# Register work fused in the expert loop, one block instead of two, and a new order of the routing steps, in a graph-attention and mixture-of-experts kernel

## The chip, the cores and the metric

The kernel runs on one core of a Trainium2 chip. The metric is the device time of one execution in microseconds (us): the median of three runs. One further execution was taken by the hardware profiler, and all rows below come from it.

## The reference, cut to what matters

64 graphs of 128 nodes with 128 features. A layer norm feeds two attention layers of 4 heads over the graph's own adjacency; input and both layers' results go through an output product, and the sum is added to x. A second layer norm feeds a feed-forward part in which each node (a "token" below) is sent to its best 2 of 8 experts.

```python
scores = jnp.einsum('bqhd,bkhd->bhqk', q, k) * scale
scores = jnp.where(adj_mask[:, None, :, :], scores, NEG_INF)
attn = jax.nn.softmax(scores, axis=-1)
out = jnp.einsum('bhqk,bkhd->bqhd', attn, v).reshape(B, N, Hd)
...
gate_scores = x @ Wg + bg
_, idx = jax.lax.top_k(gate_scores, K)
mask = jax.nn.one_hot(idx, E, dtype=x.dtype).sum(axis=-2)
h = jax.nn.gelu(jnp.einsum('td,edh->teh', xf, W1) + b1[None], approximate=False)
y = jnp.einsum('teh,ehd->ted', h, W2) + b2[None]
out = jnp.einsum('ted,te->td', y, mf)
```

## The kernel before, in words

Every fp32 product is made of three 16-bit products (high by high, high by low, low by high). So each result in PSUM is read twice: ScalarE (ACT) writes the rounded high half, VectorE (DVE) subtracts it and writes the low half.

**The attention part.** Two graphs form a unit; there are 32 units. All units are in flight together: the program is a row of steps i, and each kind of work has a lag, so that at step i it treats unit i minus lag. What stands in a step, and in which sequence, is written out by hand for each engine (`ORDER` for TensorE (PE), `ACT_ORDER`, `DVE_ORDER`, `POOL_ORDER`, `SP_ORDER`, lines 32 to 44), and each engine runs its own list strictly in sequence. The scores of a unit fill two PSUM banks bS0 and bS1 (`score`, L955). `maxima` (L788) takes the row maxima of one bank in one instruction, two in all; `exps` (L656) makes eight exponentials; `turn_probs` (L997) transposes the eight results into banks bT0 and bT1; `probs_hi` (L625) and `probs_lo` (L755) write high and low halves, one bank an instruction; `weigh` (L1005) multiplies by v. This happens for layer 0 and layer 1 of different units in each step. The attention result of a unit is added to x by `residual` (L813), which also makes the statistics of the second layer norm (`mv`).

**The routing.** It treats two units (four graphs) together, so it occurs in every other step (`PAIRED`). In the even steps i, GpSimd (POOL) makes the inverse root from `mv` (`root_again`, L494; signals `root_set`), ACT normalises and writes the high half (`high_normalised`, L674, lines 680 and 684), POOL writes the low half (`low_normalised`, L521, line 525), and SyncE (SP) starts four transposing DMAs into `x2T` (`turn_normalised`, L373, line 379). In the next, odd step PE makes the gate scores from `x2T` (`gate`, L1040), and DVE picks the two experts (`choose`, L842, lines 850 to 869), then the maxima of layer 0 (`maxima`) and the low half of h0T (L772) follow on DVE. In the even step after that PE makes the ranks (`ranks`, L1051), ACT copies them (`rk`, L691), and POOL works out the slots (`book`, L528, lines 540 to 564, some 24 small instructions). In the odd step that follows DVE reads the slot of each token (`slots_of`), and POOL writes the four graphs' rows to their slots in DRAM (`scatter`, L566, line 578).

**The expert part.** It is a second `nc.Block`, which starts when all engines have left the first. The slots are sorted by pair of experts, so each of the 91 tiles of 128 slots has one pair. Per tile: SP loads the transposed rows (L1129) and, for four tiles at once, the rows themselves (L1135); PE does 12 matmuls (`first`, L1204, recorded at L294), ACT four GELUs with a bias (L1161), DVE splits the result (L1176, L1178), PE does 14 matmuls two tiles later (`second`, L1220: L1225 and L1238), DVE adds the residual rows (L1189), POOL scatters to the output (L1145). The numbers of the pair lie in one packed word for four tiles; PE and ACT load it into a register every fourth tile (`word_of`, L1093, line 1096) and work out every address from it with register instructions (ISA and REGISTER_ALU in the orders below; FUSED_REGOPS and ALU_OP in the trace), close before the matmul that uses it.

## Time and profile before

| what | us |
|---|---|
| median of 3 runs (lowest, highest) | 873.25 (872.61, 873.3) |
| profiled execution, device time | 871.58 |
| its span, first to last instruction | 869.8 |
| PE busy in the span | 649.3 (75%) |
| DVE busy | 553.6 (64%) |
| ACT busy | 466.4 (54%) |
| POOL busy | 419.8 (48%) |

The 1.8 us between device time and span lie outside of what the profile shows. Busy time counts neither register nor semaphore instructions: an engine whose sequencer is busy with these looks idle, and the profile calls such idle time "issue". PEld is TensorE's weight load, and names that end in q (PEldq, SPq) are what an engine's queue did.

### The profile page before, as it was taken

The page shows a single profiled execution, that of the slowest core. Times are in us where ns is not written, and L with a number is a line of the kernel's source. Part 1 is how long each engine was busy: PE and PEld are TensorE (multiplying, and loading weights), DVE is VectorE, ACT ScalarE, POOL GpSimd, SP SyncE. Part 2 cuts the span into 40 slices and gives each one's busy share as a digit, 9 for nine tenths or more (in the row PEclk, how much of TensorE's full clock was granted, in tenths as well). Part 3 has the DMA queues.
Part 4 walks back from the last instruction along what each step waited for, and adds up shares of the span by engine and source line. Part 5 has one row for each costly group of instructions (what it writes and reads, how often), then busy time and mean ns, then how long its engine had stood idle before and what let it go on. Part 6 is the DMA issues. An engine that isn't in the chain of part 4 may idle for free. (4 is left out here: it accounts for less than half of the span.)

```text
span 869.8 us, 24743 instructions
## 1 busy us (share of the span) xinstructions
PE 649.3 (75%) x8271; PEld 497.3 (57%) x8271; DVE 553.6 (64%) x1603; ACT 466.4 (54%) x1413; POOL 419.8 (48%) x862
## 2 busy tenths in 40 slices
PE   2887778778778778778787875008888888888884
PEld 1675557566657657666666664006666566666562
DVE  5798778878878778788787685104444444444442
ACT  4686667568567567657766763104333334334331
POOL 3317276675574575475476446642333333333332
PEclk8898779889899899979989897558999999999997
DMA  8977011110111110110110011103322223222210
GB/s 228 285 256 226 10 45 21 39 46 20 40 45 20 40 47 19 39 52 15 39 52 16 25 40 39 37 31 83 73 67 68 62 70 71 69 67 57 44 42 1
DMA packets 95447, 55.34 MB, mean 64 GB/s; under 512 B 49226, under 2 KB 91629, under 8 KB 95330
## 3 DMA queue, kind: packets, MB, share of 16 engines
q1 hardware_dynamic: 77138, 27.76, 13.9%
q0 software_dynamic: 5984, 13.13, 4.6%
q10 hardware_dynamic: 12208, 12.87, 4.5%
q8 instruction: 75, 1.23, 0.6%
q14 instruction: 42, 0.34, 0.1%
HBM read 17.78 MB, written 27.55 MB: 52 GB/s over the span
## 5 line engine op out<-in xcount | busy, mean ns | idle before, releaser
L661 ACT ACTIVATE pr<-bS,nmax 128x128 f32<-128x128 f32 x512 | 138.9, 382 | 111.6 <-DVE nmax L791 111.5
L1145 POOL DMA_INDIRECT out<-ysum,rows x91 | 89.9, 988 | 193.1 <-DVE ysum L1189 190.2
L1176 DVE CAST hg_hi<-hg 128x512 f16<-128x512 f32 x91 | 45.0, 494 | 141.4 <-ACT hg L1161 129.7
L791 DVE TENSOR_REDUCE nmax<-bS 128x4 f32<-128x512 f32 x128 | 82.1, 683 | 9.0 <-PE bS L973 8.4
L1002 PE MATMUL bT<-ident,pr 128*128 128x128 f32 x512 | 75.5, 294 | 4.0 <-ACT pr L661 4.0
L578 POOL DMA_INDIRECT slots<-pay,slot x64 | 64.4, 1007 | 21.2 <-issue 18.7
L1002 PEld LDWEIGHTS bT<-ident,pr 128*128 128x128 f32 x512 | 64.0, 155 | 6.2 <-ACT pr L661 6.2
L1178 DVE TENSOR_TENSOR hg_lo<-hg,hg_hi 128x512 f16<-128x512 f32 x91 | 63.0, 692 | 3.1
L1161 ACT ACTIVATE hg<-bQ,b_pair 128x128 f32<-128x128 f32 x124 | 35.3, 368 | 54.5 <-PE bQ L294 54.5
L1161 ACT ACTIVATE hg<-bV,b_pair 128x128 f32<-128x128 f32 x120 | 34.3, 369 | 53.2 <-PE bV L294 53.2
L1161 ACT ACTIVATE hg<-bO,b_pair 128x128 f32<-128x128 f32 x120 | 34.2, 368 | 53.2 <-PE bO L294 52.8
L294 PE MATMUL bQ<-xrT,w_hi 128*128 128x128 f16 x248 | 33.2, 226 | 37.6 <-DMA xrT<-slots 25.6
L973 PE MATMUL bS<-k1T,q1T 32*128 32x128 f16 x768 | 35.9, 217 | 28.1 <-ACT k1T L649 17.8
L525 POOL TENSOR_TENSOR pay<-xn,pay 128x512 f16<-128x512 f32 x16 | 18.4, 1153 | 75.2 <-ACT pay L684 75.2
L779 DVE SCALAR_TENSOR_TENSOR q1T<-bO,bcols,q1T 128x256 f16<-128x256 f32 x32 | 15.4, 482 | 60.8 <-ACT q1T L649 60.8
L973 PEld LDWEIGHTS bS<-k1T,q1T 32*128 32x128 f16 x768 | 23.7, 93 | 50.1 <-ACT q1T L649 24.8
L944 PE MATMUL bO<-h0T,wa_hi 128*128 128x256 f16 x32 | 10.2, 318 | 54.0 <-DVE h0T L772 54.0
L505 POOL TENSOR_SCALAR ve<-mv 128x4 f32<-128x4 f32 x16 | 3.7, 233 | 89.2 <-DVE mv L836 89.2
L758 DVE TENSOR_TENSOR pr0T_lo<-bT,pr0T_hi 128x512 f16<-128x512 f32 x64 | 41.5, 683 | 6.0 <-ACT pr0T_hi L629 5.7
L294 PE MATMUL bV<-wa_hi,xT 128*128 128x128 f16 x256 | 44.5, 248 | 0.0
L294 PEld LDWEIGHTS bQ<-xrT,w_hi 128*128 x248 | 14.3, 98 | 50.8 <-issue 46.3
L294 PE MATMUL bV<-xrT,w_hi 128*128 128x128 f16 x240 | 32.2, 226 | 13.1 <-ACT hg L1161 6.8
(258 smaller groups left out, 2493.1 us busy)
## 6 DMA issues: line engine op xcount, KB each, us to landing
slots<-blank ACTq DMA_DIRECT2D x5, 1496.0 KB, 6.2
rows<-slots SPq DMA_DIRECT2D x22, 264.0 KB
slots<-blank ACTq DMA_DIRECT2D x3, 1632.0 KB, 10.9
adj<-in_adj SPq DMA_DIRECT2D x32, 128.0 KB, 2.2
xs<-in_x SPq DMA_DIRECT2D x7, 512.0 KB, 7.3
xrT<-slots SPq DMA_TRANSPOSE x91, 2.6
out<-ysum,rows POOLq DMA_INDIRECT x91, 2.3
staged<-in_L_ffn_W SPq DMA_DIRECT2D x1, 1024.0 KB
```

What stands on the lines that cost most here:

```text
L294: last = nc.tensor.matmul(dst, a, b, start=(m == 0), stop=(m == len(terms) - 1))
L525: nc.gpsimd.tensor_tensor(pay_part(k, 1), xn2[:, :, :], pay_part(k, 0), ALU.subtract).then_inc(lo2_set, 1)
L578: nc.gpsimd.indirect_dma_start(slots[:, :], bass.IndirectOffsetOnAxis(slot[j % 2][:, b:b + 1], 0), pay[j % PAYS][:, b, :], None).then_inc( ...
L661: last = nc.scalar.activation(pr[l][r][:, j, a, :], bS[j][:, a * T:(a + 1) * T], ACT.Exp, bias=nmax[l][r][:, j, a:a + 1])
L758: nc.vector.tensor_tensor(prT_lo[l][r][:, j, :, :].rearrange("p a b -> p (a b)"), bT[j][:, :], prT_hi[l][r][:, j, :, :].rearrange("p a b - ...
L791: nc.vector.tensor_reduce(nmax[l][r][:, j, :], bS[j][:, :].rearrange("p (a k) -> p a k", k=T), axis=AX.X, op=ALU.max, negate=True).then_in ...
L973: last = nc.tensor.matmul(bS[j][:, a * T:(a + 1) * T], qT[l][r][hs, qh, ts], kT[l][r][hs, kh, ts], start=False, stop=(qh, kh) == (1, 0) an ...
L1002: last = nc.tensor.transpose(bT[j][:, a * T:(a + 1) * T], pr[l][r][:, j, a, :], ident[:, :])
L1145: nc.gpsimd.indirect_dma_start(flat, bass.IndirectOffsetOnAxis(rows[i // SET % SETS][:, i % SET, D:D + 1].bitcast(U32), 0), ysum[k][:, :], ...
L1161: last = nc.scalar.activation(hg[i % 2][:, c, :], bH[i % 3][:, c * SLOTS:(c + 1) * SLOTS], ACT.Gelu, bias=b1_codes[:, bass.ds(k, 1), c:c + ...
L1176: nc.vector.tensor_copy(hg_hi[i % HIDDEN][:, :, :], hg[i % 2][:, :, :]).then_inc(H_hi, 1)
L1178: nc.vector.tensor_tensor(hg_lo[i % HIDDEN][:, :, :].rearrange("p c t -> p (c t)"), hg[i % 2][:, :, :].rearrange("p c t -> p (c t)"), hg_h ...
```

## The change

- **Register work of the expert loop.** All addresses of an expert follow from one number: the weights' four 16-bit parts and the b2 rows of an expert lie in one row of a tensor `experts`. PE works out the addresses of `first` in two fused register instructions ahead of its wait, and those of `second` in two more. The separate register instructions between the matmuls are gone. The numbers of four tiles are loaded as eight registers by one instruction (`numbers`) instead of one packed word. ACT's bias comes straight from `bcols`; the table `b1_pair` and the POOL copies that made it (`pair_biases`) are gone.
- **One block.** The expert part stands behind the attention part in the same block. PE waits for the last reader of each bank. Several of the expert part's buffers lie in `staged`, where the fp32 weights were.
- **Two banks an instruction.** `maxima`, `probs_hi` and `probs_lo` each treat both banks in one instruction of 1024 columns, behind both fills. The semaphores `S_max`, `T_hi` and `T_empty` are single.
- **Order.** On ACT, `high_normalised` is split: the four normalising instructions (`norm2`) stand ahead of `scores0`, the high half (`high2`) behind `rows_h1`. On POOL, `book` stands ahead of `low2` and no longer behind it.
- The two expert numbers go into the slot rows (`ab`, two buffers) within `book`, instead of their code in `root_again` and at the last `scatter`.

```diff
-PAIRED = ("gate", "ranks", "root2", "high2", "low2", "slots", "scatter")
+PAIRED = ("gate", "ranks", "root2", "norm2", "high2", "low2", "slots", "book", "scatter")
...
-ACT_ORDER = (("rows_x", 0), ("scores1", 2), ("qkv0", 0), ("probs1", 2), ("rows_h0", 1), ("scores0", 0), ("ranks", 5),
-             ("high2", 3), ("qkv1", 1), ("rows_h1", 2), ("probs0", 0))
+ACT_ORDER = (("rows_x", 0), ("scores1", 2), ("qkv0", 0), ("probs1", 2), ("rows_h0", 1), ("norm2", 3), ("scores0", 0),
+             ("ranks", 5), ("qkv1", 1), ("rows_h1", 2), ("high2", 3), ("probs0", 0))
...
-POOL_ORDER = (("rows_x", -1), ("root2", 3), ("low2", 3), ("ranks", 5), ("scatter", 6))
+POOL_ORDER = (("rows_x", -1), ("root2", 3), ("book", 5), ("low2", 3), ("scatter", 6))
...
+        experts = sb("experts", [P, E, EXPERT_BYTES], U8)
...
+        def numbers(eng, held, i):
+            if i % PACK == 0:
+                at = packed[0:1, i:i + PACK, :].rearrange("p a b -> p (a b)")
+                _, held["loaded"] = nc.values_load_multi_w_load_instructions(
+                    at, engines=[eng], min_val=0, max_val=E - 1,
...
+            return held["loaded"][2 * (i % PACK):2 * (i % PACK) + 2]
...
+                    pool.wait_ge(code_set, j + 1)
+                    nc.gpsimd.tensor_copy(pay[j % PAYS][:, :, EXPERT:EXPERT + 2], ab[j % 2][:, :, :])
                     pool.wait_ge(empty[BANK["ranks"]], n("ranks", u) + 1)
...
-                        nc.scalar.activation(prT_hi[l][r][:, j, :, :].rearrange("p a b -> p (a b)"), bT[j][:, :],
-                                             ACT.Copy).then_inc(T_hi[j], 1)
+                    nc.scalar.activation(prT_hi[l][r][:, :, :, :].rearrange("p j a b -> p (j a b)"), both_T[:, :],
+                                         ACT.Copy).then_inc(T_hi, 1)
...
+                    act.wait_ge(S_max, n(f"scores{l}", u) + 1)
                     for j in range(2):
-                        act.wait_ge(S_max[j], n(f"scores{l}", u) + 1)
...
-                        nc.vector.tensor_reduce(nmax[l][r][:, j, :], bS[j][:, :].rearrange("p (a k) -> p a k", k=T),
-                                                axis=AX.X, op=ALU.max, negate=True).then_inc(S_max[j], 1)
+                    nc.vector.tensor_reduce(nmax[l][r][:, :, :].rearrange("p j a -> p (j a)"),
+                                            both_S[:, :].rearrange("p (a k) -> p a k", k=T),
+                                            axis=AX.X, op=ALU.max, negate=True).then_inc(S_max, 1)
...
-        with nc.Block() as block:
...
                 def first(i):
-                    word, at = word_of(pe, held, i), 8 * (i % 4)
-                    chosen[i] = [pe.snap((word >> k) & 7, min_val=0, max_val=E - 1) for k in (at + 3, at)]
+                    chosen[i] = numbers(ENGINE.PE, held, i)
+                    for e in chosen[i]:
+                        for k, c in W1:
+                            pe.to_reg(e * EXPERT_BYTES + experts_at + k * 2 * HID + c * 2 * P + 2 * (P - 1))
                     pe.wait_ge(xr_in[i % LOADS], 16 * (i // LOADS + 1))
...
                 def second(i):
+                    for e in chosen[i]:
+                        pe.to_reg(e * EXPERT_BYTES + experts_at + ROWS_AT)
+                        for k, c in W2:
+                            pe.to_reg(e * EXPERT_BYTES + experts_at + k * 2 * HID + c * 2 * P)
                     pe.wait_ge(H_lo, i + 1)
```

**POOL, an even step of the attention part.** The rows before, from the end of `root_again` to the start of `book`; `pay<-xn,pay` is the low half (`low2`), and what names in square brackets say is what an instruction waits for:

```order
L514 TENSOR_SCALAR shift<-shift 128x4 [waits norm_step]
L515 IOTA pay 128x4
L519 CAST pay<-code 128x4 [waits code_set]
L525 TENSOR_TENSOR pay<-xn,pay 128x4x128 [waits hi2_set]
L540 COPY scan<-scan 128x1 [waits picked_set,X_empty]
L541 TENSOR_TENSOR fits<-room,rk 128x112
L542 TENSOR_TENSOR need<-rk,room 128x28
L543 TENSOR_SCALAR fits<-fits 128x112 [waits book_step]
```

The same place in the change, from the last instructions of `book` to the start of `rows_x` of the next step:

```order
L621 TENSOR_TENSOR lift<-lift,more 128x28
L622 TENSOR_TENSOR room<-grow,need 128x28 [waits book_step]
L623 TENSOR_TENSOR end_at<-end_at,lift 128x28
L582 TENSOR_TENSOR pay<-xn,pay 128x4x128 [waits hi2_set,book_step]
L538 TENSOR_TENSOR xn<-xs,rstd 128x256 [waits adj_in0,ln_ready,V_fill,S_fill1]
L541 TENSOR_SCALAR mask<-adj 128x256
L544 TENSOR_TENSOR xn<-xn,nmr 128x256 [waits xn_mul]
```

The low half has moved from the front of the 24 instructions of `book` to behind them.

**ACT, an even step.** Before, from the high half of h0T to that of q1T:

```order
L642 ACTIVATE h0T<-bQ,bcols 128x256 [waits Q_fill]
L661 ACTIVATE pr_0<-bS,nmax_0 128x128 [waits S_max0]
L661 ACTIVATE pr_0<-bS,nmax_0 128x128 x3
L661 ACTIVATE pr_0<-bS,nmax_0 128x128 [waits S_max1]
L661 ACTIVATE pr_0<-bS,nmax_0 128x128 x3
L691 ACTIVATE rk<-bX 128x140 [waits place_set,X_fill]
L680 ACTIVATE xn<-pay,shift,root 128x128 [waits lo2_set,root_set]
L680 ACTIVATE xn<-pay,shift,root 128x128 x3
L684 ACTIVATE pay<-xn 128x4x128 [waits xn2_set]
L649 ACTIVATE q1T<-bO,bcols 128x256 [waits O_fill]
```

In the change, from h0T to the high half of the normalised rows:

```order
L707 ACTIVATE h0T<-bQ,bcols 128x256 [waits Q_fill]
L745 ACTIVATE xn<-pay,shift,root 128x128 [waits lo2_set,root_set]
L745 ACTIVATE xn<-pay,shift,root 128x128 x3
L726 ACTIVATE pr_0<-both_S,nmax_0 128x128 [waits S_max]
L726 ACTIVATE pr_0<-both_S,nmax_0 128x128 x7
L759 ACTIVATE rk<-bX 128x140 [waits place_set,X_fill]
L714 ACTIVATE q1T<-bO,bcols 128x256 [waits O_fill]
L714 ACTIVATE k1T<-bQ,bcols 128x256 [waits Q_fill]
L717 ACTIVATE v_hi<-bV 128x8x32 [waits V_fill]
L707 ACTIVATE h1T<-bX,bcols 128x256 [waits X_fill]
L752 ACTIVATE pay<-xn 128x4x128 [waits xn2_set]
```

The four normalising instructions `xn<-pay,shift,root` now stand ahead of the eight exponentials and of the copy `rk`; the high half `pay<-xn` stands behind the q, k, v and h1T of the same step.

**PE, a tile of the expert part that begins with a load.** Before (a good half of `first`; the pattern goes on, with one or two register instructions ahead of nearly every second or third matmul):

```order
L1238 MATMUL bS<-w_lo,hg_hi 128x128
L1238 MATMUL bS<-w_hi,hg_lo 128x128
L1096 TENSOR_LOAD packed
L1096 ISA x2
L294 REGISTER_ALU x2
L294 ISA
L294 MATMUL bV<-xrT,w_hi 128x128 x2
L294 REGISTER_ALU
L294 MATMUL bV<-xrT,w_lo 128x128
L294 ISA
L294 MATMUL bV<-xrT,w_hi 128x128 x2
L294 REGISTER_ALU
```

In the change (a whole tile):

```order
L299 TENSOR_LOAD packed
L1217 ISA x2
L344 MATMUL bV<-staged,experts 128x128 x12
L1231 ISA
L1233 ISA
L1239 MATMUL both_S<-experts,ones_t 128x128 x2
L1248 MATMUL both_S<-experts,staged 128x128 x12
```

16 separate register instructions and 6 fused ones a tile have become 4 fused ones, none of them between two matmuls of a group.

## Rows read from the trace of the kernel before

**Rows 1.** Windows by stage: us; busy us (count) of PE, PEld, DVE, ACT, POOL; PEclk; DMA; GB/s

```profile
104.00:523.70 419.70, 333.77 (x4817) 269.43 (x4816) 329.95 (x1005) 282.37 (x831) 251.16 (x575) 0.89 0.12 34
523.70:577.80 54.10, 12.61 (x154) 9.64 (x151) 15.40 (x73) 10.33 (x27) 36.86 (x97) 0.58 0.13 39
594.10:862.00 267.90, 225.96 (x2320) 159.75 (x2317) 124.13 (x269) 100.44 (x352) 89.87 (x91) 1.00 0.26 60
```

**Rows 2.** Waits in the expert part, 620 to 840 us: us in total, times, longest

```profile
DVE hg_hi L1176 <- ACT hg L1161: 104.3, 67, 2.0
PE bQ L294 <- ACT hg L1161: 5.9, 7, 1.0
```

**Rows 3.** Register instructions on PE, and the output scatter: ns min/median/max, first and last start

```profile
L294 PEldq ALU_OP  x705: 32/36/47, 587.0 to 853.2; - x177
L294 PEldq FUSED_REGOPS  x364: 46/46/46, 587.2 to 853.1; - x182
L1096 PEldq TENSOR_LOAD <-packed x23: 297/301/508, 586.1 to 845.6; - x23
L1145 POOL DMA_INDIRECT out<-ysum,rows x91: 982/982/1047, 596.3 to 859.7; - x91
```

**Rows 4.** Timeline of PE in the attention part: 18 matmuls of 128 columns without register instructions

```profile
309.33 0.22 PE L1033 MATMUL bX<-wo_hi,xT 128*128 128x128 f16 x1
...
310.28 0.22 PE L1037 MATMUL bX<-wo_hi,h1T 128*128 128x128 f16 x1
```

**Rows 5.** Timeline of POOL, an even step: end of `root_again`, low half, first and last of `book`

```profile
301.25 0.25 POOL L514 TENSOR_SCALAR shift<-shift 128x4 f32<-128x4 f32 x1
...
306.72 1.16 POOL L525 TENSOR_TENSOR pay<-xn,pay 128x512 f16<-128x512 f32 x1 [4.97 <-ACT pay L684]
307.82 0.19 POOL L540 COPY scan<-scan 128x1 f32<-128x1 f32 x1
...
315.19 0.24 POOL L564 TENSOR_TENSOR end_at<-end_at,lift 128x28 f32<-128x28 f32 x1
```

**Rows 6.** Timeline of ACT in the same step

```profile
302.11 2.17 ACT L661 ACTIVATE pr<-bS,nmax 128x128 f32<-128x128 f32 x8 [1.78 <-DVE nmax L791]
304.12 0.34 ACT L691 ACTIVATE rk<-bX 128x140 f32<-128x140 f32 x1
304.29 1.69 ACT L680 ACTIVATE xn<-pay,shift,root 128x128 f32<-128x128 f32 x4
306.00 0.63 ACT L684 ACTIVATE pay<-xn 128x512 f16<-128x512 f32 x1
```

**Rows 7.** SP's timeline behind that low half, and time to landing of all such transposes

```profile
307.90 6.04 SPq L379 DMA_TRANSPOSE x2T<-pay  x4
...
DMA to landing us min/median/max: 2.3/2.9/9.0
```

**Rows 8.** Timeline of DVE in the odd step that follows: gate scores read, then maxima

```profile
316.67 0.18 DVE L850 TENSOR_TENSOR gs<-bX,bg_bc 128x32 f32<-128x32 f32 x1
...
318.98 1.28 DVE L791 TENSOR_REDUCE nmax<-bS 128x4 f32<-128x512 f32 x2
```

**Rows 9.** Groups by shape, 100 to 500 us: busy us, mean ns, idle before

```profile
L791 DVE TENSOR_REDUCE nmax<-bS 128x4 f32<-128x512 f32 x98 | 62.9, 683 | 5.1 <-PE bS L973 4.6
L758 DVE TENSOR_TENSOR pr0T_lo<-bT,pr0T_hi 128x512 f16<-128x512 f32 x49 | 31.8, 683 | 4.5 <-ACT pr0T_hi L629 4.2
L629 ACT ACTIVATE pr0T_hi<-bT 128x512 f16<-128x512 f32 x50 | 27.8, 608 | 3.7 <-PE bT L1002 3.7
L766 DVE TENSOR_TENSOR xT<-bV,xT 128x256 f16<-128x256 f32 x24 | 9.9, 412 | 0.0
L637 ACT ACTIVATE xT<-bV 128x256 f16<-128x256 f32 x24 | 9.2, 383 | 23.7 <-PE bV L925 23.7
```

**Rows 10.** Timeline between the two blocks: POOL's last slot scatter, SP's first load

```profile
576.80 0.96 POOL L578 DMA_INDIRECT slots<-pay,slot  x1 [0.30 <-issue]
...
583.44 0.94 SPq L1123 DMA_DIRECT2D tab<-slots  x1
```

More of the change, by code:

```diff
@@ L19 @@
 AX = mybir.AxisListType
+ENGINE = mybir.EngineType
 P = 128
@@ L172, in gnn_moe_kernel @@
         topf = sb("topf", [P, G, 2])
-        ab = sb("ab", [P, G, 2])
+        ab = [sb(f"ab{p}", [P, G, 2]) for p in range(2)]
         code = [sb(f"code{p}", [P, G]) for p in range(2)]
@@ new lines, in gnn_moe_kernel @@
+        xrT = [from_staged((2, SLOTS), F16, 2) for _ in range(LOADS)]
+        hg = [from_staged((2 * NC, SLOTS), F32, 4) for _ in range(2)]
+        hg_hi = [from_staged((2 * NC, SLOTS), F16, 2) for _ in range(HIDDEN)]
+        hg_lo = [from_staged((2 * NC, SLOTS), F16, 2) for _ in range(HIDDEN)]
+        rows = [sb(f"rows{k}", [P, SET, D + 4], I32) for k in range(SETS)]
+        ysum = [sb(f"ysum{k}", [P, D]) for k in range(SCATTERS)]
+        bH = [bank["Q"], bank["V"], bank["O"]]
+        bY = [bank["X"], bS[0], bS[1], bT[0], bT[1]]
@@ new lines, in gnn_moe_kernel @@
+        tab_in, tab_set = sem("tab_in"), sem("tab_set")
+        xr_in = [sem(f"xr_in{k}") for k in range(LOADS)]
+        rows_in = [sem(f"rows_in{k}") for k in range(SETS)]
+        H_fill, H_gelu, H_hi, H_lo = sem("H_fill"), sem("H_gelu"), sem("H_hi"), sem("H_lo")
+        Y_fill, y_set = sem("Y_fill"), sem("y_set")
+        def numbers(eng, held, i):
[3 more added lines that the diff above has]
+                    at, engines=[eng], min_val=0, max_val=E - 1,
+                    skip_runtime_bounds_check_because="numbers of experts, or zero, as this program wrote them")
+            return held["loaded"][2 * (i % PACK):2 * (i % PACK) + 2]
@@ L265, in n, with expert_part, filled_in_all @@
+        def expert_part(e, k, c, dt):
+            return experts_flat[:, bass.ds(e * EXPERT_BYTES + k * 2 * HID + c * 2 * P, 2 * P)].bitcast(dt)
+        experts_flat = experts[:, :, :].rearrange("p e b -> p (e b)")
         def n(filled, u):
             return uses(filled, u, UNITS)
+        def filled_in_all(name):
+            fills = [f for work, _ in ORDER for f in ([part + work[3] for part in "qkv"] if work[:3] == "qkv" else [work])
+                     if BANK[f] == name]
+            return sum(due(f, u, UNITS) for f in fills for u in range(UNITS))
@@ L710, in _ @@
                 })
+                act.wait_ge(tab_set, 2)
+                held = {}
+                for i in range(TILES):
+                    columns = [(e * 4 * NC, c) for e in numbers(ENGINE.Activation, held, i) for c in range(NC)]
+                    for at, c in columns:
+                        act.to_reg(at + bcols_at + 4 * (6 + c))
+                    act.wait_ge(H_fill, i + 1)
+                    if i >= 2:
+                        act.wait_ge(H_lo, i - 1)
+                    for q, (at, c) in enumerate(columns):
+                        last = nc.scalar.activation(hg[i % 2][:, q, :], bH[i % 3][:, q * SLOTS:(q + 1) * SLOTS], ACT.Gelu,
+                                                    bias=bcols_b[:, bass.ds(at + 4 * (6 + c), 4)].bitcast(F32))
+                    last.then_inc(H_gelu, 1)
             @block.vector
```

272 lines of the change are left out of this document (114 added, 158 removed).

## The prediction, made before the changed kernel was run

> **What bounds the kernel now.** I read the windows by stage first [rows 1]. Three stretches matter: the attention part (104 to 524 us, with PE at 80% and DVE at 79%), its drain (54 us with PE almost idle and POOL at 68%), and the expert part (268 us). They have different bounds.
>
> In the expert part the waits [rows 2] show everyone waiting for PE in a circle, DVE for ACT's GELU and so on, but PE itself waited for ACT only 5.9 us in 220 on that bank. So what is PE doing? A stretch without register instructions gives the floor: 18 matmuls of 128 columns start within 0.95 us, 17 intervals of 0.056 us [rows 4]. A tile has 12 + 14 = 26 matmuls, so 1.46 us. Yet POOL's 91 scatters start from 596.3 to 859.7 [rows 3], which is 2.93 us a tile. The missing 1.47 us are PE's sequencer: 16 separate and 6 fused register instructions a tile (order before), two waits, and every fourth tile a load of 0.301 us. Less a share of 0.15 us for the load and what belongs to it, 1.32 us over 24 of them is 0.055 us each, of which they show 0.032 to 0.046 as their own duration [rows 3]. **This part is bound by PE's instruction stream, not by its array.**
>
> The attention part is a chain through all engines. For the change one section of it counts. In an even step ACT's `rk` ends at 304.46 [rows 6]; POOL had its root at 301.50, waited 4.97 us, wrote the low half at 306.72 and then did `book` from 307.82 to 315.43, 7.6 us [rows 5]. SP's four transposes took 307.90 to 313.94 [rows 7]; the last of them was issued some 1.3 us before that and landed about 2.9 us later, so at about 315.6. In the odd step DVE read the gate scores at 316.67, and only 2.3 us later came to the maxima [rows 8]. The x2T data were in time by 1 us, no more.
>
> **The change part by part.**
>
> *Register work: -95 us.* Per tile 4 fused register instructions, 2 waits and a quarter of a load remain. With 0.055 us for each of the 6 and nothing hidden, 1.46 + 0.33 = 1.79; the shared load adds about as much as before, but a part of it all runs ahead of a busy array: I take 1.85 us. The next bounds are lower: DVE has 124 us of work for 91 tiles, 1.37 each, ACT 1.10, POOL 0.99 [rows 1]. Some 88 tiles' worth lies in the stretch from 594.1 us at the full clock [rows 1]; the first three I leave as they are. 88 x (2.93 - 1.85) = 95. Low end of the tile: 1.5 us (all hidden, just above array and DVE), 126 us gained. High end: the load now fills eight registers. If eight cost eight times 0.301 us, it adds 2.1 us every fourth tile, so 0.53 a tile: 2.38 us, 48 us gained. I take the single load's price, its nearest row, since one instruction reads eight neighbouring bytes.
>
> The Trainium skill, page Runtime: NRT & Kernel Launch, section on instruction fetch mechanics, speaks against that: it puts a TENSOR_LOAD at about 200 ns a register even in bulk. By it (an estimate) the load would take 1.6 us, 0.33 us a tile more, and the sum would be 29 us higher. One register took 0.301 us here; no run here shows eight.
>
> *One block: -3 us.* POOL's last slot scatter ends at 577.76; SP issues the load of the table at 583.44 [rows 10]. In the change SP waits only for the landing. I take 2.4 us for it, near the transposes' 2.3 at least [rows 7]: 580.2. That gives 3.2 us; between 0, if the landing is the wait, and 5.7.
>
> *`book` ahead of the low half: +4.6 us a pair of steps.* `rk` is there at 304.46; `book` with its 7.6 us ends at 312.1, and only then comes the low half, at 306.72 before: 5.4 to 5.5 us later. All of it goes to SP's transposes (6.0 us) and their landing, less the slack of about 0.9. What is late next: PE stands at `gate`, behind it sums1, qkv1, probs0 and scores1; DVE stands at L850, behind it the maxima of layer 0 and h0T's low half; ACT then waits for the maxima. So no engine has other work, and the whole 4.6 us count. POOL's 4.97 us of idle time are filled by this, and `book` ends 3 us earlier, but the slots are wanted only in the odd step and nothing above waited for them: worth nothing.
>
> *Normalising ahead of the exponentials: +1.1 us a pair.* ACT began the exponentials at 302.11 [rows 6]. Now four normalising instructions (1.69 us) come first, and they wait for the root at 301.50 [rows 5]: they end at 303.2, so exponentials and `rk` come 1.1 us later, and `book` hangs on `rk`. The q1T behind them comes 1.2 us earlier (1.69 and 0.63 are gone from there), but that branch now has slack, as the gate is late: worth nothing.
>
> *Two banks an instruction: +0.5 us a pair.* From 256 to 512 columns DVE goes from 412 to 683 ns, ACT from 383 to 608 [rows 9]. By these slopes 1024 columns take about 1.22 us on DVE and 1.06 on ACT, for 1.37 and 1.22 in two: A step has two layers, so DVE gains 0.15 us four times a step (1.2 us a pair) and ACT 0.16 twice (0.6 a pair). Against it, the first exponential waits for both banks, 0.54 us more, and DVE's low half can no longer run beside ACT's high half of the other bank, about 0.5 us more; both happen twice a step and lie partly on the chain. Bounds: -1 (all gain, DVE being busy 79%) to +2; I take +0.5, since in the section above the engines wait for a result and not for a free engine.
>
> Together 6.2 us a pair. `book` stands ahead of a low half 15 times; the last is in the drain. 14 x 6.2 = **+87 us**.
>
> *Drain: +3 us.* There the low half waits for `book`, 7.6 us, instead of for ACT, 2.3: up to 5.3 later; but the scatter of the group before no longer stands in front of the last `book`, which gives some back. Between 0 and 5.3.
>
> *At nothing:* POOL's copies for `b1_pair` (POOL idle there), the expert numbers' cast within `book` (0.2 us, was in `root_again`), the new buffers (same sizes, no new wait).
>
> Sum: -95 - 3 + 87 + 3 = -8. Against the profiled execution's 871.6 us that is 863.6; the median of the runs shown lies 1.7 us above it: **865 us**. So it is the difference of two large terms, and I trust each to some 20 us only.
>
> **The rivals.**
>
> A. *The gate does not wait* (794 us). The order puts the low half behind `book`, but if `book` or the transposes ran faster without what ran beside them, or if the odd step had other slack, the 14 x 4.6 = 64 us fall away, and with them most of the 0.5: 865 - 71. For it: SP's 6.04 us hold one long transpose, 1.2 each would be 5. Against it: `book`'s 24 steps wait for each other, and the gate's result is read with 1 us of slack.
>
> B. *The register load is paid by the register* (slower, 912 us). Place: PE's sequencer at L299, every fourth tile. Price: 8 x 0.301 us, so a tile of 2.38 us, 88 x 0.53 = 47 us more. It decides the sign from a load of about 0.7 us: 8 us over 88 tiles is 0.09 a tile, 0.36 us a load more than 0.3. For it: 0.301 us is long beside the 0.046 of a register instruction [rows 3], so it is the fetching of a value that costs. Against it: it is one instruction for eight neighbouring bytes. By the skill's price of 200 ns the same rival gives 894.
>
> C. *The clock falls* (slower, 890 us). PE idles near 9 us in each odd step, and mean granted clock in this part is 0.89 now, but 0.58 in the drain, where PE works in spells [rows 1]. If half of PE's chained work after the gate, some 2 us at the full clock, runs at 1.2 GHz: 14 x 1.8 = 25 us more. The Trainium skill, page TensorE: Matmul & The Clock Gate, section on what is actually happening, says that idleness throttles the array to half rate; the trace agrees in the drain's 0.58.
>
> **How the numbers follow.** Forecast 0.47 (845 to 885), A 0.18, B 0.22, C 0.13. Faster or slower means by over 0.2%, 1.7 us, about what a measurement of this kernel can tell from no change. Of the forecast's 0.47 some 0.34 lie below 871.5 and 0.10 above 875; with A that is faster 0.53, same 0.04, slower 0.43. The range goes from A's 794 less a little to B's 912 less its tail: 790 to 908.
>
> **What would show it.** Right: the POOL scatters of the expert part 1.8 to 1.9 us apart; TENSOR_LOAD near 0.3 us; PE waiting for a DMA into `x2T` 4 to 6 us at `gate` in every odd step, and DVE at L850's counterpart as long; pairs of steps of 38 us, where 13 of them take 419.7 us now [rows 1], 32.3 each. Wrong: no wait at `gate` (A); TENSOR_LOAD of 1.6 us and more (B); a clock well below 0.85 in the attention part (C); scatters over 2.3 us apart with a short load, which would mean that fused instructions of six operations cost more than 0.055 us.

## The result, and the profile after

The changed kernel takes **853.35 us** (median of four runs, 852.02 to 854.61) against 873.27 before: ratio 0.9773, 95% interval 0.9753 to 0.9794. The forecast was 865 us. Its sign was right and the time lies in its range, but the gain is 20 us where the sum gave 8: less than half of the effect was forecast. The profiled execution of the change took 852.15 us, its span is 850.4 us (before 869.8).

The windows by stage after, same columns as [rows 1]: twelve pairs of steps, the end of the attention part with its drain, and the expert part.

```profile
110.00:561.00 451.00, 316.31 (x4443) 238.66 (x4440) 304.61 (x832) 254.57 (x722) 235.07 (x535) 0.86 0.11 30
561.00:663.50 102.50, 38.65 (x530) 30.05 (x526) 40.09 (x140) 30.24 (x84) 51.90 (x137) 0.66 0.10 29
680.00:846.00 166.00, 129.63 (x2256) 126.08 (x2253) 117.73 (x263) 98.39 (x344) 98.27 (x90) 0.98 0.43 94
```

Cut the span at the end of POOL's last slot scatter: 577.76 before [rows 10], 662.96 now (the first row below). Everything ahead of that point became 85.2 us longer, everything behind it 104.6 us shorter (292.0 to 187.4). So the result is again the difference of two large numbers. The timeline between the two parts, where the block's border was:

```profile
662.00 0.96 POOL L633 DMA_INDIRECT slots<-pay,slot  x1 [0.30 <-issue]
664.50 0.94 SPq L437 DMA_DIRECT2D tab<-slots  x1
667.01 0.33 DVE L995 CAST packed<-tab 1x182 uint8<-1x182 int32 x1 [9.57 <-DMA tab<-slots]
669.81 1.46 PE L344 MATMUL bQ<-staged,experts 128*128 128x128 f16 x12 [20.46 <-issue]
```

SP issues the load of the table 1.5 us after the scatter's end; before it was 5.7 us. The first output scatter comes 14.2 us after the last slot scatter, before 18.5.

**The expert part.** Register instructions, loads and the output scatter, the counterparts of [rows 3] (ns min/median/max, first and last start):

```profile
L299 ACTq TENSOR_LOAD <-packed x23: 1722/1793/1906, 667.4 to 828.3; - x23
L299 PEldq TENSOR_LOAD <-packed x23: 1920/1980/2111, 667.4 to 827.9; - x23
L1217 PEldq FUSED_REGOPS  x182: 60/67/78, 669.6 to 832.2; - x182
L1231 PEldq FUSED_REGOPS  x91: 74/74/74, 671.7 to 835.0; - x91
L646 POOL DMA_INDIRECT out<-ysum,rows x91: 982/1124/1312, 677.2 to 840.0; - x91
```

A tile takes (840.0 - 677.2) / 90 = 1.81 us, before 2.93; 90 tiles give the 100.6 us. But the load takes 1.98 us and not 0.3. How the two go together is seen in PE's timeline, from one load to the next, four tiles:

```profile
750.56 0.83 PE L344 MATMUL bO<-staged,experts 128*128 128x128 f16 x12 [1.27 <-ACT staged L792]
...
752.01 0.83 PE L344 MATMUL bQ<-staged,experts 128*128 128x128 f16 x12
...
753.46 0.83 PE L344 MATMUL bV<-staged,experts 128*128 128x128 f16 x12
...
754.91 0.83 PE L344 MATMUL bO<-staged,experts 128*128 128x128 f16 x12
...
757.81 0.83 PE L344 MATMUL bQ<-staged,experts 128*128 128x128 f16 x12 [1.28 <-ACT staged L792]
```

The starts lie 1.45 us apart, which is 26 intervals of 0.056, the floor of [rows 4]: in these tiles the fused register instructions cost nothing. PE's sequencer runs ahead of the array, and the array goes on with what is queued: a load of 2.0 us began at 755.4 us, and the twelve matmuls that start from 755.69 us on were still carried out during it. Only at the load, every fourth tile, does the array run dry: 2.90 us instead of 1.45. The releaser that the view names there, ACT, had long been done (its GELUs on that bank ended at 754.0 us); it is PE's own load. Four tiles take 7.25 us, 1.81 each.

**The attention part.** The groups of the page (busy us, mean ns | idle before, releaser):

```profile
L726 ACT ACTIVATE pr<-both_S,nmax 128x128 f32<-128x128 f32 x512 | 138.8, 380 | 196.9 <-DVE nmax L874 196.8
L874 DVE TENSOR_REDUCE nmax<-both_S 128x8 f32<-128x1024 f32 x64 | 77.9, 1217 | 3.5 <-PE both_S L1090 3.5
L344 PE MATMUL bX<-wg_hi,x2T 128*128 128x8 f16 x128 | 7.7, 170 | 97.5 <-DMA x2T<-pay 94.0
L841 DVE TENSOR_TENSOR pr0T_lo<-both_T,pr0T_hi 128x1024 f16<-128x1024 f32 x32 | 39.2, 1224 | 31.7 <-ACT pr0T_hi L694 31.6
L934 DVE TENSOR_TENSOR gs<-bX,bg_bc 128x32 f32<-128x32 f32 x16 | 3.1, 191 | 77.5 <-PE bX L344 72.7
L694 ACT ACTIVATE pr0T_hi<-both_T 128x1024 f16<-128x1024 f32 x32 | 34.0, 1061 | 11.0 <-PE both_T L1119 11.0
```

The durations of 1.22 and 1.06 us are those worked out from [rows 9]. PE waits 94 us for the transposed rows at the gate; 21 us of them are one wait in the drain, the rest is about 5 us in each pair. In the kernel before it waited 16.2 us in all, 13.6 of them in the drain. From one root's end to the next, a pair of steps takes 37.6 us (451.0 over twelve) where it took 32.3. The last instruction of POOL's root, first and last start between 108 and 566 us:

```profile
L574 POOL TENSOR_SCALAR shift<-shift x13: 243/244/249, 110.4 to 561.4; 128x4 f32<-128x4 f32 x13
```

One pair in the timeline, rows of several engines in order of time, answering to [rows 5 to 8]:

```profile
298.77 1.65 ACT L745 ACTIVATE xn<-pay,shift,root 128x128 f32<-128x128 f32 x4 [0.66 <-POOL shift L574]
302.32 0.32 ACT L759 ACTIVATE rk<-bX 128x140 f32<-128x140 f32 x1
302.71 0.18 POOL L599 COPY scan<-scan 128x1 f32<-128x1 f32 x1 [3.72 <-ACT rk L759]
303.83 0.70 ACT L752 ACTIVATE pay<-xn 128x512 f16<-128x512 f32 x1
310.28 1.15 POOL L582 TENSOR_TENSOR pay<-xn,pay 128x512 f16<-128x512 f32 x1
311.46 5.37 SPq L429 DMA_TRANSPOSE x2T<-pay  x4
318.46 0.19 PE L344 MATMUL bX<-wg_hi,x2T 128*128 128x8 f16 x1 [5.40 <-DMA x2T<-pay]
318.98 0.19 DVE L934 TENSOR_TENSOR gs<-bX,bg_bc 128x32 f32<-128x32 f32 x1 [5.07 <-PE bX L344]
```

The low half starts 7.6 us behind the first instruction of `book`, though the high half had been there since 304.5. PE stands 5.4 us, DVE 5.1.

### The profile page after: what moved, and what is told of

Its sections match the earlier page's. It is cut to its first block and busy times, and to the rows that moved or that the text cites. A ratio compares the mean times of both kernels' runs of the same rounds, so it can differ in the third digit from the quotient of the medians.

```text
span 850.4 us, 22634 instructions
## 1 busy us (share of the span) xinstructions
PE 567.3 (67%) x8271; PEld 458.3 (54%) x8271; DVE 547.0 (64%) x1475; ACT 457.6 (54%) x1349; POOL 428.8 (50%) x860
## 5 line engine op out<-in xcount | busy, mean ns | idle before, releaser
L726 ACT ACTIVATE pr<-both_S,nmax 128x128 f32<-128x128 f32 x512 | 138.8, 380 | 196.9 <-DVE nmax L874 196.8
L1119 PE MATMUL both_T<-ident,pr 128*128 128x128 f32 x512 | 78.1, 288 | 14.7 <-ACT pr L726 14.7
L874 DVE TENSOR_REDUCE nmax<-both_S 128x8 f32<-128x1024 f32 x64 | 77.9, 1217 | 3.5 <-PE both_S L1090 3.5
L1119 PEld LDWEIGHTS both_T<-ident,pr 128*128 128x128 f32 x512 | 61.0, 150 | 23.2 <-ACT pr L726 23.1
L1001 DVE CAST staged<-staged 128x512 f16<-128x512 f32 x91 | 42.7, 469 | 43.8 <-ACT staged L792 39.7
L1003 DVE TENSOR_TENSOR staged<-staged 128x512 f16<-128x512 f32 x91 | 63.0, 692 | 3.1
L841 DVE TENSOR_TENSOR pr0T_lo<-both_T,pr0T_hi 128x1024 f16<-128x1024 f32 x32 | 39.2, 1224 | 31.7 <-ACT pr0T_hi L694 31.6
L841 DVE TENSOR_TENSOR pr1T_lo<-both_T,pr1T_hi 128x1024 f16<-128x1024 f32 x32 | 39.2, 1225 | 14.5 <-ACT pr1T_hi L694 14.5
L862 DVE SCALAR_TENSOR_TENSOR q1T<-bO,bcols,q1T 128x256 f16<-128x256 f32 x32 | 15.5, 483 | 48.5 <-ACT q1T L714 48.5
L792 ACT ACTIVATE staged<-bQ,bcols 128x128 f32<-128x128 f32 x124 | 35.5, 368 | 20.7 <-PE bQ L344 16.9
L792 ACT ACTIVATE staged<-bV,bcols 128x128 f32<-128x128 f32 x120 | 34.3, 368 | 20.3 <-PE bV L344 20.2
```

Of the source, the lines that this page charges most:

```text
L726: last = nc.scalar.activation(pr[l][r][:, j, a, :], bS[j][:, a * T:(a + 1) * T], ACT.Exp, bias=nmax[l][r][:, j, a:a + 1])
L792: last = nc.scalar.activation(hg[i % 2][:, q, :], bH[i % 3][:, q * SLOTS:(q + 1) * SLOTS], ACT.Gelu, bias=bcols_b[:, bass.ds(at + 4 * (6 + ...
L841: nc.vector.tensor_tensor(prT_lo[l][r][:, :, :, :].rearrange("p j a b -> p (j a b)"), both_T[:, :], prT_hi[l][r][:, :, :, :].rearrange("p ...
L862: nc.vector.scalar_tensor_tensor(out=dst[l][r][:, 1, :], in0=bank_of(f)[:, 0:TOK], scalar=bias[l], in1=dst[l][r][:, 0, :], op0=ALU.add, op ...
L874: nc.vector.tensor_reduce(nmax[l][r][:, :, :].rearrange("p j a -> p (j a)"), both_S[:, :].rearrange("p (a k) -> p a k", k=T), axis=AX.X, o ...
L1001: nc.vector.tensor_copy(hg_hi[i % HIDDEN][:, :, :], hg[i % 2][:, :, :]).then_inc(H_hi, 1)
```

## The experiments

All times are medians of four runs (five for e18), taken beside runs of the kernel before on the same chip; those gave 872.1 to 873.8 us. The 95% interval of a ratio to before amounts to about 2 us to either side (3.3 for e8, 2.5 for e17).

### Loads of fewer registers

```diff
-        PACK = 4
+        PACK = 1        # e2; 2 in e3
```

> The changed kernel with expert numbers loaded for one tile at a time (two registers, 91 loads an engine) in place of four tiles (eight registers, 23 loads). Theory 1 (a load is paid by the register, 0.25 us each, and the array has some 0.95 us of matmuls queued when a load begins): a load takes about 0.5 us, is hidden, and a tile goes from 1.81 to 1.46 to 1.50 us; time 853 - 90 x 0.33 = 823 us (818 to 830). Rival (a load is paid by the instruction, 2.0 us whatever its size): each tile waits 1.3 us, 2.7 us a tile, time about 930 us. In between, 0.3 us an instruction and 0.2 a register: 0.7 us, hidden as well, 823 us.

> The changed kernel with expert numbers loaded for two tiles at a time (four registers, 46 loads an engine). By the register: a load takes about 1.0 us, some 0.2 to 0.35 us of it past the queued matmuls, so 1.55 to 1.63 us a tile and a time of 829 to 837 us. By the instruction: 2.0 us a load, 1.3 exposed every second tile, 2.1 us a tile, about 880 us.

Measured: e2 **837.83 us**, e3 **842.43**. PE's loads and the output scatter of e2:

```profile
L299 PEldq TENSOR_LOAD <-packed x91: 517/522/746, 666.4 to 818.2; - x91
L646 POOL DMA_INDIRECT out<-ysum,rows x91: 982/1147/1498, 675.8 to 826.1; - x91
```

PE's loads of e3:

```profile
L299 PEldq TENSOR_LOAD <-packed x46: 983/1032/1181, 667.1 to 820.5; - x46
```

With 0.301 us for one register [rows 3], 0.52 for two, 1.03 for four and 1.98 for eight, a load costs some 0.06 us and 0.24 for each register. The rival, a price by the instruction, is out. Both runs came out slower than expected (818 to 830 and 829 to 837 us). The expected 1.46 us a tile did not come in e2: 150.3 / 90 = 1.67. The waits of e2 between 700 and 815 us (us, times, longest) name something new, transposed rows that come late:

```profile
PE bV L344 <- DMA staged<-slots: 4.2, 4, 2.4
PE bQ L344 <- DMA staged<-slots: 2.9, 4, 1.4
PE bO L344 <- DMA staged<-slots: 2.5, 4, 1.5
```

### What bounds a tile then

```diff
-        LOADS, HIDDEN, SET, SETS, BEHIND = 4, 4, 4, 3, 2
+        LOADS, HIDDEN, SET, SETS, BEHIND = 8, 4, 4, 3, 2        # e7, e8
...
-            if i % PACK == 0:
+            if i == 0:                                          # e8 alone
```

> e2_pack1 (a load of two registers for each tile) with eight buffers for the transposed rows in place of four. Theory 1 (a tile took 1.67 us there and not 1.46 because PE waited for transposes issued late behind SP's loads of rows; the buffers set how early they go): PE's waits for them vanish, 1.46 to 1.52 us a tile, 838 - 90 x 0.18 = 822 us. Rival (SP's transposes or the DMA queues themselves are too slow, or POOL's or DVE's work bounds a tile at 1.6 us): 834 to 838 us.

> e7_pack1_loads8 with the two expert numbers loaded once, for the first tile, and used for all; all register arithmetic, matmuls and transfers stay (the experts of the other tiles are not chosen: that part of the computation is left out). Theory 1 (a two-register load of 0.52 us and the fused register instructions both run ahead of the array and cost nothing): the same as e7_pack1_loads8 within 2 us. Rival A (a load still costs half of its 0.5 us): 20 us less than e7. Rival B (fused instructions cost 0.055 us each, as the prediction took): a tile stays at 1.7 us or more with no load at all.

Measured: e7 **838.51 us**, e8 **836.71**. More buffers give nothing, so that theory fell. No load at all gives nothing either, within 2 us. That says that a load of two registers does not reach the total here, not that PE never feels it: both kernels take 1.64 to 1.65 us a tile, above the floor, so something else sets their pace. In PE's timeline between 700 and 810 us the `first` groups of e8 start 1.45 or 1.46 us apart 46 times, those of e7 only 21 times, with many at 1.47 to 1.6: with a load in each tile a few hundredths of a microsecond show. In e3 the four-register load of 1.03 us stretches every second tile to about 1.9 us. So of a load some 0.5 us is covered, in all three sizes. SP's timeline in e8:

```profile
747.41 5.06 SPq L443 DMA_TRANSPOSE staged<-slots  x4
752.63 0.47 SPq L449 DMA_DIRECT2D rows<-slots  x1
753.14 6.39 SPq L443 DMA_TRANSPOSE staged<-slots  x4
759.69 0.47 SPq L449 DMA_DIRECT2D rows<-slots  x1
760.20 5.57 SPq L443 DMA_TRANSPOSE staged<-slots  x4
```

SP is hardly ever idle in this stretch: four transposes and a load of rows take 5.7 to 7.1 us, and four tiles' matmuls only 5.8. Taken one by one from 700 to 812 us, the transposes fill about 96 us of SP's queue and the loads of rows 8. Most transposes take 1.25 us, and four of these with a load of rows would be 5.5 us, less than PE needs; but about one in five takes longer, up to 3.3 us. Two runs tried to relieve SP. Both have the attention part as before (e5 below), and e17 is the kernel that they are compared with; e12 moves the loads of rows to ACT's queue, e18 makes them half as many.

```diff
-                        sp.dma_start(rows[m % SETS][:, 0:end - i, :],
+                    act.dma_start(rows[m % SETS][:, 0:end - i, :],        # e12, behind the GELUs of every fourth tile
...
-        LOADS, HIDDEN, SET, SETS, BEHIND = 4, 4, 4, 3, 2
+        LOADS, HIDDEN, SET, SETS, BEHIND = 8, 4, 8, 2, 2                  # e18
```

> e5_old_all with the numbers loaded for one tile at a time and the loads of rows moved from SP's queue to ACT's. Theory 1 (in e8_held_loads8 SP's queue was never empty: four transposes of 5.0 to 6.4 us and one load of rows of 0.5 in 1.65 us a tile, so SP is what bounds a tile once the register load is hidden; without the rows the transposes fit): 1.46 to 1.52 us a tile, 768.8 - 90 x 0.32 = 740 us (738 to 744). Rival A (the transposes' own slow ones keep 1.6 us a tile): 750 to 754 us. Rival B (issuing on ACT's queue delays GELU): above 754 us.

> e5_old_all (768.8 us) with the numbers loaded for one tile at a time. If e2_pack1's gain of 15.5 us stands whole: 753 us. If only e15_norm_pack1's 12.4: 756 us. Theory: 752 to 757 us, the fastest so far. Rival (the gain is lost in this setting): 762 us or more.

> e17_old_pack1 with rows loaded for eight tiles at a time in two buffers (12 loads on SP's queue in place of 23) and eight buffers for the transposed rows. Theory 1 (SP's queue is the bound of a tile: 11 loads of 0.47 us and the waits before them go): 5 to 9 us less than e17, 1.56 to 1.60 us a tile. Rival (the slow ones among the transposes set the rate wherever the loads of rows stand): within 2 us of e17.

Measured: e12 **766.12 us**, e17 **755.51**, e18 **753.15** (751.15 to 757.25). In e12 PE waits for no transposed row any more, but its waits between 620 and 745 us show ACT late:

```profile
ACT staged L798 <- issue: 13.6, 9, 3.2
PE both_T L1247 <- DVE staged L1011: 6.1, 5, 2.3
PE both_S L1247 <- DVE staged L1011: 5.5, 6, 1.7
```

A tile took 1.81 us there. That is rival B of its expectation. e18 against e17 is undecided: 2.4 us less in the median, with ranges that overlap. In this stretch SP's queue is as full with half the loads of rows:

```profile
649.45 12.48 SPq L444 DMA_TRANSPOSE staged<-slots  x8
662.26 0.36 SPq L450 DMA_DIRECT2D rows<-slots  x1
662.67 13.11 SPq L444 DMA_TRANSPOSE staged<-slots  x8
```

Eight transposes fill 13 us here, 1.6 a tile. But over 620 to 732 us transposes and loads together fill only about 99 of 112 us in e18 (103 in e17), and SP stands still up to 2.8 us ahead of a load of rows, which the program makes wait for earlier scatters to land; a tile still takes 1.67 us. So PE waits for late transposed rows in all these kernels, but what sets 1.64 to 1.67 us is open: the slow ones among the transposes, or with e18's two large buffers also the wait for the scatters. What makes a transpose slow, no run shows.

### One block or two

```diff
+        with nc.Block() as block:        # the five expert parts of the engines behind it
```

> The changed kernel with the expert part in a second block again. Theory 1 (one block saves what the profiles show between the last slot scatter's end and the first output scatter, 18.5 us before and 14.2 us after): 853.4 + 4.3 = 857.7 us (856 to 860). Rival (the first tiles' shorter register work gave those 4.3 us, and SP's earlier load is hidden by the landing of the scatters): 853 to 855 us.

Measured: **855.44 us**, 2.1 more than the change. The ratios to before are 0.9793 and 0.9773, each uncertain by 0.002, so a gain between 0 and about 4 us. That is consistent with the prediction's 3, and 0 is not excluded. The expectation's 856 to 860 was just missed.

### The attention part, one edit at a time

The three edits of this part were put back in several combinations. The pieces are these; a kernel has the changed form of what the table names, and the form of before of the others:

```diff
-POOL_ORDER = (("rows_x", -1), ("root2", 3), ("book", 5), ("low2", 3), ("scatter", 6))
+POOL_ORDER = (("rows_x", -1), ("root2", 3), ("low2", 3), ("book", 5), ("scatter", 6))
...
-ACT_ORDER = (... ("rows_h0", 1), ("norm2", 3), ("scores0", 0), ("ranks", 5), ("qkv1", 1), ("rows_h1", 2), ("high2", 3), ("probs0", 0))
+ACT_ORDER = (... ("rows_h0", 1), ("scores0", 0), ("ranks", 5), ("norm2", 3), ("high2", 3), ("qkv1", 1), ("rows_h1", 2), ("probs0", 0))
...
-                    act.wait_ge(S_max, n(f"scores{l}", u) + 1)
                     for j in range(2):
+                        act.wait_ge(S_max[j], n(f"scores{l}", u) + 1)
```

and likewise one instruction and one semaphore for each bank in `maxima`, `probs_hi` and `probs_lo`.

> The changed kernel with its orders on POOL and ACT put back: the low half ahead of the ranks' block on POOL, the four normalising instructions and the high half together behind the ranks' copy on ACT. Everything else stays. Theory 1 (the place of that block makes the gate wait for its transposed rows, 94 us of PE waiting over 16 pairs): the waits for the DMA into x2T fall below 1 us each, pairs of steps go from 37.6 back to about 32.5 us, and the time to 853 - 15 x 5.1 - 3 = 773 us (765 to 790). Rival (the two-bank instructions carry a good part of the longer step, or the gate's wait only hid others): 810 to 845 us with the wait for x2T gone and another in its place.

> The changed kernel with maxima and both halves of the probabilities one bank an instruction again (two semaphores each), all else as changed. Theory 1 (the merging is worth little, since the chain and not DVE's time bounds a step; the prediction gave it 0.5 us a pair against the change): 846 us (840 to 853). Rival A (DVE's saved 1.2 us a pair count): 853 + 15 x 1.2 = 871 us. Rival B (the exponentials' wait for both banks is the greater part of the longer step): 825 us or less.

> The changed kernel with the orders of POOL and ACT put back and the halves one bank an instruction again: of the change only the register work and the one block stay. Theory 1 (the merging costs 1.9 us a pair of steps, 34.2 in e1_old_order against 32.3 before, which the gate's wait hid in e4_halves): pairs of 32.3 us, time 803 - 14 x 1.9 - 8 (the first pairs, as in e4_halves) = 768 us (762 to 775). Rival (the pairs of 34.2 us come from the single block or the buffers and not from the merging): about 795 us, the 8 us of e4_halves less.

> The changed kernel with ACT's order alone put back (normalising instructions and high half together behind the ranks' copy), POOL's order as changed. Theory 1 (the four normalising instructions ahead of the exponentials delay them and the ranks' copy by 1.1 us, and the block that the low half waits for hangs on that copy): 853 - 14 x 1.1 = 838 us. Rival (the ranks' copy waits for something else, or q1T's path takes what is given back): 850 to 856 us.

> The changed kernel with POOL's order alone put back (low half ahead of the ranks' block); ACT keeps its new order, the normalising instructions ahead of the exponentials. With e1_old_order (802.9) this sizes the normalising. Theory 1 (normalising ahead of the exponentials costs 0.3 us a pair, as e6_norm_late's 4.7 us over 15 pairs show, and the place of the block carries the rest): 805 to 811 us. Rival A (the prediction's 1.1 us a pair): 818 to 820 us. Rival B (the high half and with it the low half come 2 us earlier than with the old order of ACT, and gain): 790 to 800 us.

> e1_old_order with the maxima one bank an instruction again, the probabilities' halves over two banks as changed. It splits the 34 us between e1_old_order (802.9) and e5_old_all (768.8). Theory 1 (the exponentials' wait for both banks is the greater part, since ACT waits 39 us for maxima in four pairs there and 29.5 without the merging): 775 to 783 us. Rival (DVE's low half behind ACT's 1.06 us high half over both banks is the greater part): 790 to 798 us.

> e5_old_all with the ranks' block ahead of the low half on POOL, as in the change, and nothing else. The prediction's 4.6 us a pair and 3 in the drain would give 768.8 + 15 x 4.6 + 3 = 841 us. Theory 1 (the gate waits for the transposes by what the low half comes later, and the other two edits are hidden in that wait): 835 to 848 us. Rival (the block's place costs what e6_norm_late shows over e1_old_order, 46 us, and the rest comes from the halves): 812 to 818 us.

> e5_old_all with the normalising instructions ahead of the exponentials and the high half behind h1T on ACT, as in the change, and nothing else. The prediction's 1.1 us a pair would give 785 us. Theory 1 (as in e9_low_first against e1_old_order, the high half and with it the low half and the gate's rows come some 2 us earlier, and q1T is no longer behind the normalising): 756 to 762 us. Rival (that gain was only there because the two-bank instructions had made that path late): 766 to 771 us.

> e5_old_all with the maxima over two banks an instruction, as in the change, and nothing else. Theory 1 (it costs what e11_order_unmax showed when it was undone, 7.6 us, since all exponentials wait for both banks): 774 to 779 us. Rival A (the maxima's merging costs nothing by itself; DVE's gain of 0.15 us a time pays for it): 767 to 771 us. Rival B (the two mergings overlap, and the maxima alone cost most of the 34 us): above 785 us.

> e14_norm_alone with the numbers loaded for one tile at a time. If both gains add: e14_norm_alone less 15.5 us, about 743 us (740 to 747). If the expert part does not keep its gain in this setting (its 1.67 us a tile rests on SP's queue): 750 us or more.

| kernel | block place | normalising ahead | maxima merged | probabilities merged | us | against e5 | pair of steps, us |
|---|---|---|---|---|---|---|---|
| e5_old_all | | | | | 768.75 | 0 | 32.3 |
| e13_book_alone | x | | | | 830.05 | +61.3 | 36.6 |
| e14_norm_alone | | x | | | 770.89 | +2.1 | 32.4 |
| e16_maxima_alone | | | x | | 783.50 | +14.8 | 33.4 |
| e11_order_unmax | | | | x | 795.26 | +26.5 | 34.2 |
| e1_old_order | | | x | x | 802.86 | +34.1 | 34.4 |
| e9_low_first | | x | x | x | 792.48 | +23.7 | 33.5 |
| e4_halves | x | x | | | 845.17 | +76.4 | 37.5 |
| e6_norm_late | x | | x | x | 848.65 | +79.9 | 37.5 |
| the change | x | x | x | x | 853.35 | +84.6 | 37.6 |

A pair of steps is again read from the ends of POOL's root, as for the change, over 11 to 13 pairs.

Several of the expectations above were missed. e1 was to come back to 773 us and stayed at 803, which is how the price of the two-bank instructions was found. e6 and e13 fell between their two theories. In e9, e11 and e14 a rival was right. e16 cost twice what its theory said and fitted none of its three. Only e4 and e5 came out as their first theory had it.

Read from e5 downwards in the direction of the change: the block's place adds 61.3 us, normalising ahead then adds 15.1 (e4 less e13), the two-bank instructions then 8.2 (the change less e4). Read in another sequence the same edits cost something else. Behind the block's place the two-bank instructions add 18.6 (e6 less e13) and normalising only 4.7 after them (the change less e6). Alone, the two-bank instructions cost 34.1 and normalising 2.1, and with the two-bank instructions but without the block's place normalising *gains* 10.4 (e9 against e1). So the block's place costs most in every setting (45.8 to 74.3 us), and what the other two cost depends on what stands beside them. e15 took 758.51 us, not the 740 to 747 that were expected if both gains add: the gain of the small loads is 12.4 us there (15.5 in e2).

The gate's wait shows how they hide each other. PE's wait for the transposed rows (us, times, longest), first of e5 from 140 to 560 us, then of e13 and e4 from 240 to 500. In e5 it is no wait of the full steps, as 13.6 of its 16.2 us are one wait:

```profile
PE bX L345 <- DMA x2T<-pay: 16.2, 2, 13.6
```

of e13,

```profile
PE bX L345 <- DMA x2T<-pay: 25.9, 7, 3.9
```

and of e4:

```profile
PE bX L345 <- DMA x2T<-pay: 40.0, 7, 6.0
```

In e13 it is 3.7 us a pair, in e4 5.7, and in the change 5.25 (21.0 us in the four pairs from 223 to 374 us). With the gate late anyway, part of what the two-bank instructions add to the rest of a step falls into that wait and takes 0.5 us off it. The other part of the 2.1 us a pair that they cost alone is not accounted for by this row.

What they cost without that cover is seen on ACT and DVE at the same place of a step, first e5, then e11, where one instruction treats both banks:

```profile
309.78 1.10 ACT L695 ACTIVATE pr0T_hi<-both_T 128x512 f16<-128x512 f32 x2
310.45 1.28 DVE L843 TENSOR_TENSOR pr0T_lo<-both_T,pr0T_hi 128x512 f16<-128x512 f32 x2
```

and e11:

```profile
321.40 1.04 ACT L694 ACTIVATE pr0T_hi<-both_T 128x1024 f16<-128x1024 f32 x1
322.48 1.23 DVE L841 TENSOR_TENSOR pr0T_lo<-both_T,pr0T_hi 128x1024 f16<-128x1024 f32 x1 [0.32 <-ACT pr0T_hi L694]
```

Both instructions are a little shorter than the two before. But DVE now starts 1.08 us behind ACT instead of 0.67, and the two together take 2.31 us from ACT's start to DVE's end instead of 1.95. This comes four times in a pair of steps, and ACT's start has to wait for the transposes of both banks besides. Four times 0.36 us is 1.4 of the 1.9 us a pair of e11; that the wait for both banks is the rest is not shown.

## Where the prediction was right, and which of its sizes failed

The direction came out as told, and so did the two large mechanisms: a tile freed of its register instructions, and a gate that waits behind the block. What failed is the size of the effect, 8 us forecast and 20 measured. Two terms of the sum carry that: "88 x (2.93 - 1.85) = 95" for the register work, which measured 100.6, and "4.6 us a pair" with 3 in the drain, 67 us, for the block ahead of the low half, which measured 61.3.

**Register work and block: 104.6 measured against 98.** A tile takes 1.81 us and not 1.85, and 90 tiles gained and not 88 ("the first three I leave as they are"): the first makes 3.4 us, the second 2.2. The block, taken at 3, showed 4.3 between the two scatters and 2.1 in e10. e5 prices the two edits without the rest of the change: 768.75 us against 872.59 for the kernel before beside it, 103.8 less, with pairs of steps at 32.3 us as before.

**The 1.85 us was near by luck, from two errors of opposite sign.** Its sum was 1.46 + 6 x 0.055 for fused instructions and waits + a cheap load. In fact these instructions cost nothing where no load stands, the starts being 1.45 us apart, and the load costs 0.36 a tile. The 0.055 us came from dividing a tile's excess by its register instructions. That was a price of 22 instructions that stood between matmuls. The change has 4 and has them ahead of the matmuls; no run put few between them or many ahead of them, so whether the number or the place took the price away stays open.

**Attention part: 85.2 measured against 90 in the sum.** The block ahead of the low half was priced by the right chain. Alone (e13) it costs 61.3 us, a pair 4.2 longer, with PE and DVE standing as said. The low half came 5.4 us later there, as worked out. Two sizes on the way were off. The slack was read as 0.9 us at DVE's read at 316.67 us, but the first matmul that needs the rows stood at

```profile
316.04 0.18 PE L294 MATMUL bX<-wg_hi,x2T 128*128 128x8 f16 x1
```

in the kernel before, which is 0.4 us behind the landing at about 315.6. And four transposes took 5.0 to 5.4 us in e13, where they take 5.5 to 6.2 in e5: the "1.2 each would be 5" that the prediction named in favour of rival A. 5.4 less 0.4 less 0.8 makes the 4.2.

Normalising ahead, 1.1 x 14 = 15.4, measured 15.1 on top of the block's place: a pair is 0.9 us longer in e4 than in e13, and POOL's wait for the ranks' copy goes from 2.8 to 3.7 us a pair, which is the reason that was given. Without the block in front of the low half the same edit costs 2.1 us.

Two banks an instruction, 0.5 x 14 = 7, measured 8.2 on top of both, and this agreement is luck. From the second root on, twelve pairs take 451.0 us in the change and 449.6 in e4, 0.1 a pair. The other 7.0 us lie ahead of that root (110.4 us against 103.4), where the sum had nothing. Taken by itself the edit costs 34 us, about 2.1 a pair, at the prediction's upper bound of 2, and behind the block's place alone 18.6. Part of the difference is covered by the gate's wait, as the section above shows. The text did not name that cover, and whoever had put the block back in its place would have met the rest. So the terms agree one by one in this sequence of the edits only; their total does not depend on it.

**Why this failed the forecast.** The attention part's 4.8 us, 5.6 of the register work, 1.3 of the block and -0.3 behind the last scatter are the 11.4 us between the sum's 8 and the 19.4 by which the span became shorter. Each of the two large sums was held to within 7%; their difference could not be held so closely. (The chances, too, do not add up exactly: 0.34 + 0.18 is 0.52 for faster and 0.10 + 0.22 + 0.13 is 0.45 for slower, where the text has 0.53 and 0.43.)

**Rivals.** A, the gate does not wait: refuted by 5 us of waiting a pair, and by e13. B, the load paid by the register: its mechanism is right, 1.98 us for eight, and "I take the single load's price" was the wrong choice. Its consequence, 2.38 us a tile, was wrong all the same, because it set no cover against the load: some 0.5 us of it passes under queued matmuls (the fourth tile takes 1.45 us longer and not 1.98), and the fused instructions' 0.33 were not there to be added to. The Trainium skill, page Runtime: NRT & Kernel Launch, section on instruction fetch mechanics, gives about 200 ns a register. The page speaks of registers loaded from HBM; here they come from an SBUF tile, and the loads of eight show 0.25 on PE and 0.22 on ACT, so the figure is near and somewhat low. C, the clock falls: it went from 0.89 to 0.86 in the attention part, 0.83 in e13 (100 to 500 us). No run changed the clock alone, so what the lower clock costs within the measured terms stays open; since the three terms, forecast without it, come to 90 us and the whole lengthening is 85.2, there is little room for another 25 us as C asked for.

**Best version.** The new order and the two-bank instructions cost 84.6 us and give nothing back. Without them, and with loads of two registers, the kernel takes 755.5 us (e17; e18 753.2): ratio to before 0.8642, interval 0.8613 to 0.8671.

## What to carry to other kernels

Ask of each register instruction whether matmuls are already queued behind which it can run: here 0.06 us each vanished, while a load of eight registers at 1.98 us outlasted the queue by 1.45 us and one of two at 0.52 us hardly did. Before an edit is priced at little, name the wait that covers it and price it again without that wait: the same merging cost 8, 19 and 34 us, by what stood beside it. A sum of terms that match one by one can still hold one that matches by luck, so look in which stretch each was paid. And where a forecast is the difference of two terms near 90 us, an error of 6% in each can exceed the whole effect that was forecast.

## What was not expected of the hardware

- A load into registers is linear in their number: 0.301, 0.52, 1.03 and 1.98 us for 1, 2, 4 and 8 on PE; 0.47, 0.98 and 1.79 for 2, 4 and 8 on ACT.
- Fused register instructions of 0.060 to 0.078 us, four a tile, left 26 matmuls in 1.45 us, 0.056 us apart, in the tiles without a load.
- With small loads or none, e2, e7, e8, e17 and e18 all take 1.64 to 1.67 us a tile, whatever the number of buffers, and PE waits for transposed rows. A transposing DMA mostly holds SP's queue for 1.25 us, and about one in five for longer, up to 3.3 us in e8. Whether these set the pace is not shown.
